# A decoder layer on eight cores: softmax denominators turned into columns by transfers, a written order of work, and the mask as a one-row product

## What was changed

Denominators: "den" of the first seven pairs becomes four products with 32 columns of ones, each over 256 columns of the sums; ScalarE copies 128x256 of them in turned order, and a transfer of 128 times 8 numbers brings them into columns, one number for each query. VectorE takes the reciprocal of 128x8 numbers. "norm" goes; "wo" reads the values as they came from "pv", each head with its 64 rows into a bank of its own, and "res" multiplies by the reciprocal and adds, in eight operations of 128x128. The last pair had this form already, with its denominators made as columns by TensorE; it gets its copy from PSUM in two halves, and other banks.

The list: `AHEAD_OF_TILE` says for each `st` tile what stands ahead of it, and `BEHIND_LAST` what follows.

The mask: a product of one row of ones with the mask row (bfloat16, 2^120 for the largest float) starts each bank of cross-attention scores, and the scores accumulate on it; VectorE's addition of the mask goes, and "max" and "rel" read PSUM.

```diff
+AHEAD_OF_TILE = {
...
+    (2, 3): "sq 4 2, add 5, sq 4 3, sum 1",
+    (3, 0): "hi 5, pv 0 1",
+    (3, 1): "sum 2",
+    (3, 2): "lo 5, pv 0 2, pv 0 3, pvout 0, sq 5 0, m 4, sq 5 1",
+    (3, 3): "den 0, wo 0, sq 5 2, denout 0",
+    (4, 0): "sq 5 3",
+    (4, 1): "proj 6 0, sq 6 0, hi1 5, m 5",
+    (4, 2): "sq 6 1, swap 6 0, rc 0",
+    (4, 3): "res 0, sq 6 2, pv 1 0, sq 6 3",
...
+}
+BEHIND_LAST = ("den 6, wo 6, denout 6, rc 6, sum 15, pv 7 0, pv 7 1, pv 7 2, pv 7 3, den 7, wo 7 0, wo 7 1, res 6, pvout 7, "
+               "rc 7, res 7 0, res 7 1")
 def attention_plan():
...
+    plan = []
+    for n in range(H):
         for t in range(QT):
...
+            if (n, t) in AHEAD_OF_TILE:
+                plan += entries(AHEAD_OF_TILE[n, t])
+            plan.append(("st", n, t))
+    return plan + entries(BEHIND_LAST)
 # SyncE's queue
+                elif e[0] == "denout":
+                    sp.wait_ge(a_dens, e[1] + 1)
+                    sp.dma_start(dcols[:].rearrange("q j t -> q (j t)"),
+                                 dsb[0:P:32, 0:2 * P].rearrange("i (m n) -> i m n", m=32)).then_inc(a_dcols, 16)
 # TensorE, den
-                    for j in range(2):
-                        ins = nc.tensor.matmul(mb[HD * j:HD * j + HD, :], ones[:], psums[:, (2 * p + j) % 4], start=True, stop=True)
+                    sums = psums[:, 2 * (p % 2):2 * (p % 2) + 2].rearrange("k j (t q) -> k (j t) q", t=QT)
+                    for n in range(4):
+                        ins = nc.tensor.matmul(mb[32 * n:32 * n + 32, 0:2 * P], ones[:, 0:32], sums[:, :, 32 * n:32 * n + 32], start=True, stop=True)
 # TensorE, wo
-                            ins = nc.tensor.matmul(mb[:, t * P:(t + 1) * P], onorm[:, p % 2, t * P:(t + 1) * P], wos[:, p],
-                                                   start=True, stop=True)
+                            for j in range(2):
+                                rows = slice(HD * j, HD * j + HD)
+                                ins = nc.tensor.matmul(mb[j][:, t * P:(t + 1) * P], otsb[rows, p % 2, t * P:(t + 1) * P], wos[rows, p],
+                                                       start=True, stop=True)
 # TensorE, cross-attention scores
+                        for half in range(2):
+                            nc.tensor.matmul(STB[half][:], onesb[0:1, :], maskb[0:1].unsqueeze(1).broadcast_to([1, 2 * XH, S2]),
+                                             start=True, stop=False)
 # VectorE, rc, norm, res
-                        nc.vector.reciprocal(rden[:, cols], dsb[:, cols]).then_inc(a_rc, 1)
+                    nc.vector.reciprocal(rlast[:, k].rearrange("p j t -> p (j t)"), src).then_inc(a_rc, 1)
-                    nc.vector.tensor_tensor(onorm[:, p % 2], otsb[:, p % 2], rden[:], ALU.mult).then_inc(a_norm, 1)
-                        nc.vector.tensor_tensor(res, arrived(("wo", p))[:], res, ALU.add).then_inc(a_mfree[turn(("wo", p))[0]], 1)
+                        for j in range(2):
+                            for t in range(QT):
...
+                                ins = nc.vector.scalar_tensor_tensor(out=xres[:, t], in0=mb[j][:, t * P:(t + 1) * P],
+                                                                     scalar=rlast[:, k, j, t:t + 1], in1=xres[:, t], op0=ALU.mult, op1=ALU.add)
 # VectorE, cross-attention
-                    nc.vector.tensor_tensor(flat(xs), STB[f][:].rearrange("p (n s) -> p n s", s=S2),
-                                            maskb[:].unsqueeze(1).broadcast_to([P, 2 * XH, S2]), ALU.add).then_inc(x_masked, 1)
```

More of the change, by code:

```diff
@@ L31 @@
 EPS = 1e-5
-BIG = float(np.finfo(np.float32).max)
+BIG = 2.0 ** 120
 AUX = 64
@@ L66, in job_of @@
     return JOBS.index(("q", g, p))
-AHEAD = 3
-LATE = 2
 ROWS_PE = 1
 LATER_AT = 6
-LARGE_AT = 5
-def attention_plan():
[L87 to L142, removed]
-        for t in range(QT):
[L144 to L157, removed]
@@ new lines, with entries @@
+AHEAD_OF_TILE = {
[63 rows of a table added]
+}
+BEHIND_LAST = ("den 6, wo 6, denout 6, rc 6, sum 15, pv 7 0, pv 7 1, pv 7 2, pv 7 3, den 7, wo 7 0, wo 7 1, res 6, pvout 7, "
+               "rc 7, res 7 0, res 7 1")
+def attention_plan():
+    def entries(text):
+        return [(e.split()[0], *map(int, e.split()[1:])) for e in text.split(", ")]
+    plan = []
+    for n in range(H):
+        for t in range(QT):
+            if (n, t) in AHEAD_OF_TILE:
+                plan += entries(AHEAD_OF_TILE[n, t])
+            plan.append(("st", n, t))
+    return plan + entries(BEHIND_LAST)
@@ L160 @@
 PLAN = attention_plan()
 TURNS = [e for e in PLAN if e[0] in ("v", "prep") or e[0] == "proj" and e[1] not in EARLY or e[:1] + e[2:] == ("wo",)
-         or e[0] == "den" and e[1] < PAIRS - 2]
+         or e[0] == "den" and e[1] < PAIRS - 1]
 def turn(e):
@@ L247, in decoder_kernel @@
         auxk, auxq = psums[:, 0], psums[0:4 * KV, 0:G]
-        rden, rlast = sb("rden", [P, L]), sb("rlast", [P, QT, 2])
+        rden, rlast = sb("rden", [P, L]), sb("rlast", [P, 2, 2, QT])
+        dcols = sb("dcols", [P, 2, QT])
         onorm = sb("onorm", [P, 2, L])
@@ L261, in decoder_kernel @@
         mask8 = sb("mask8", [P, S2], U8)
-        maskf, maskb = sb("maskf", [P, S2]), sb("maskb", [P, S2])
+        maskf, maskb = sb("maskf", [P, S2]), sb("maskb", [P, S2], BF16)
         xs = rope_c[:, 0:2].rearrange("p a l -> p (a l)").rearrange("p (t h s) -> p t h s", t=QT, h=XH)
@@ L301, in den_bank @@
         def den_bank(p):
-            return MISC[turn(("den", p))[0]] if p < PAIRS - 2 else ROWB
+            return MISC[turn(("den", p))[0]] if p < PAIRS - 1 else MAXB[0]
         s_x = [sem(f"s_x{half}") for half in range(2)]
@@ L320, in decoder_kernel @@
         a_sq, a_mx, a_m, a_mrow = sem("a_sq"), sem("a_mx"), sem("a_m"), sem("a_mrow")
+        a_dcols = sem("a_dcols")
         a_mdma = [sem(f"a_mdma{n}") for n in range(2)]
@@ L326, in decoder_kernel @@
         x_tp, x_xT, x_s, x_exp, x_p = (sem(f"x_{n}") for n in ("tp", "xT", "s", "exp", "p"))
-        x_mask, x_masked, x_max, x_sum, x_rc = (sem(f"x_{n}") for n in ("mask", "masked", "max", "sum", "rc"))
+        x_mask, x_max, x_sum, x_rc = (sem(f"x_{n}") for n in ("mask", "max", "sum", "rc"))
         x_rel = sem("x_rel")
@@ L347, in early_bank, with last_banks @@
             return STB[turned] if i == 1 else OUTB
+        def last_banks(half):
+            return ((MAXB[1], STB[1]), (OUTB, STB[0]))[half]
         def score_bank(g, t):
@@ L592, in attention @@
                     pe.wait_ge(a_psum, 2 * p + 2)
-                    if p < PAIRS - 2:
+                    if p < PAIRS - 1:
                         mb, done = take(e), a_misc[turn(e)[0]]
                     else:
[L596 to L601, removed]
-                            for j in range(2):
-                                ins = nc.tensor.matmul(mb[:, 2 * t + j:2 * t + j + 1], psums[:, (2 * p + j) % 4, t * P:(t + 1) * P],
+                        pe.wait_ge(a_mx, LAST_EXP)
+                        for j in range(2):
+                            for t in range(QT):
+                                ins = nc.tensor.matmul(den_bank(p)[:, QT * j + t:QT * j + t + 1], psums[:, (2 * p + j) % 4, t * P:(t + 1) * P],
                                                        ones[:, 0:1], start=True, stop=True)
-                        ins.then_inc(done, 1)
+                        ins.then_inc(a_den, 1)
                         return
-                    for j in range(2):
-                        ins = nc.tensor.matmul(mb[HD * j:HD * j + HD, :], ones[:], psums[:, (2 * p + j) % 4], start=True, stop=True)
+                    sums = psums[:, 2 * (p % 2):2 * (p % 2) + 2].rearrange("k j (t q) -> k (j t) q", t=QT)
+                    for n in range(4):
+                        ins = nc.tensor.matmul(mb[32 * n:32 * n + 32, 0:2 * P], ones[:, 0:32], sums[:, :, 32 * n:32 * n + 32], start=True, stop=True)
                     ins.then_inc(done, 1)
@@ L612, in attention @@
                     if len(e) == 2:
-                        pe.wait_ge(a_norm, p + 1)
+                        pe.wait_ge(a_outs, p + 1)
                         pe.wait_ge(s_wo, 16)
-                        mb = take(e)
+                        if p == 0:
+                            pe.wait_ge(a_mrow, ROWS_PE)
+                        else:
+                            pe.wait_ge(a_mfree[turn(("wo", p - 1))[0]], frees(("wo", p - 1)))
+                        mb = (ROWB, take(e))
                         for t in range(QT):
-                            ins = nc.tensor.matmul(mb[:, t * P:(t + 1) * P], onorm[:, p % 2, t * P:(t + 1) * P], wos[:, p],
-                                                   start=True, stop=True)
+                            for j in range(2):
+                                rows = slice(HD * j, HD * j + HD)
+                                ins = nc.tensor.matmul(mb[j][:, t * P:(t + 1) * P], otsb[rows, p % 2, t * P:(t + 1) * P], wos[rows, p],
```

(100 more changed lines are left out.)

## The program it belongs to

```python
x = x + attn(layernorm(x), Wq, Wk, Wv, Wo)            # 16 heads of 64, 4 key heads, rotary, position bias
x = x + xattn(layernorm(x), ctx_768, mask, ...)       # 8 heads over 32 context rows, masked
x = x + ffn_block(layernorm(x), ...)                  # 16 heads of 8, then a gated choice of 1 of 8 experts

# attn, per sequence (512 x 128)
a = softmax(q @ k.T / 8 + slope * (key_pos - query_pos))
out = (a @ v).reshape(l, 16 * 64) @ Wo
# xattn
sim = where(mask, q @ k.T / 8, -3.4e38); out = softmax(sim) @ v @ W_o + b_o
```

## Where the time went without the edit

| what | value |
|---|---|
| time, median of 3 | 209.36 us (208.23 to 209.44) |
| the profiled execution | 207.44 us, span 205.7 us |
| spans of the cores | 204.2 to 205.7 us |
| granted TensorE clock | 0.982 to 1.0 |
| TensorE busy | 189.2 us (92%) |
| VectorE busy | 149.9 us (73%) |
| ScalarE busy | 108.7 us (53%) |
| GpSimd busy | 105.3 us (51%) |

### Its profile

How to read it: one execution, slowest core, us unless ns; L and a number is a source line. 1 busy time by engine, 2 the same in 40 slices (tenths; PEclk the granted TensorE clock), 3 DMA queues, 4 the chain that set the end, 5 groups by cost and what they waited for, 6 DMA issues and landing times. The chain is left out here.

```text
span 205.7 us, 3423 instructions; the slowest of 8 cores (204.2 to 205.7 us)
## 1 busy us (share of the span) xinstructions
PE 189.2 (92%) x1251; PEld 124.4 (60%) x1251; DVE 149.9 (73%) x272; ACT 108.7 (53%) x194; POOL 105.3 (51%) x87
## 2 busy tenths in 40 slices
PE   7968989999999899999999999988889899987994
PEld 7745767645556446554564635666877444476993
DVE  2678858887899979979889788387786886027224
ACT  2369787778976584565452444442306376840020
POOL 7312977589469765875777575726031960000000
PEclk9999999999999999999999999999999999999999
DMA  4984164651336853836652000000000000000000
GB/s 87 257 222 114 33 148 104 158 128 32 102 102 156 204 137 70 226 103 164 154 107 66 0 7 0 0 0 3 0 3 0 0 0 3 0 3 0 3 2 13
DMA packets 10957, 14.97 MB, mean 73 GB/s; under 512 B 4187, under 2 KB 5467, under 8 KB 10908
## 3 DMA queue, kind: packets, MB, share of 16 engines
q1 hardware_dynamic: 10940, 14.75, 29.7%
HBM read 8.36 MB, written 0.07 MB: 41 GB/s over the span
## 5 line engine op out<-in xcount | busy, mean ns | idle before, releaser
L1225 ACT ACTIVATE probs<-bank 128x512 f32<-128x512 f32 x64 | 37.5, 601 | 28.3 <-PE bank L579 27.6
L1345 POOL TENSOR_TENSOR psums<-psums,probs 128x512 f32<-128x512 f32 x32 | 45.0, 1406 | 8.9 <-ACT probs L1225 7.0
L943 DVE TENSOR_REDUCE mneg<-bank 128x1 fp32r<-128x512 f32 x64 | 42.1, 673 | 10.2 <-PE bank L547 9.6
L547 PE MATMUL bank<-khaux,qaux 96*128 96x512 f32 x64 | 29.2, 464 | 3.2 <-DMA qaux<-qhi 1.0
L586 PE MATMUL bank<-probs,vst 128*64 128x512 f32 x128 | 31.0, 605 | 0.0
L578 PE MATMUL bank<-qaux,khaux 97*128 97x512 f32 x64 | 28.6, 446 | 0.5 <-ACT probs L1225 0.5
L640 PE MATMUL bank<-onesb 128*128 128x128 bf16 x378 | 27.4, 231 | 1.5 <-DVE onesb L852 1.1
L640 PEld LDWEIGHTS bank<-onesb 128*128 128x128 bf16 x378 | 24.6, 105 | 3.7 <-DVE onesb L852 1.1
L1345 POOL TENSOR_TENSOR psums<-probs 128x512 f32<-128x512 f32 x16 | 20.4, 1275 | 11.3 <-ACT probs L1225 11.3
L547 PEld LDWEIGHTS bank<-khaux,qaux 96*128 96x128 f32 x64 | 19.6, 309 | 10.9 <-DVE mneg L943 5.7
L579 PE MATMUL bank<-qfull,klohi 128*128 128x512 f32 x64 | 25.5, 399 | 0.0
(11 more groups left out here) (196 smaller groups left out, 303.2 us busy)
## 6 DMA issues: line engine op xcount, KB each, us to landing
qfull<-qhi SPq DMA_DIRECT2D x16, 128.0 KB, 2.5
qfull<-qlo SPq DMA_DIRECT2D x16, 128.0 KB, 2.4
warena<-in_w SPq DMA_DIRECT2D x4, 512.0 KB, 4.4
w2s<-in_w SPq DMA_DIRECT2D x4, 512.0 KB, 4.6
qaux<-qhi SPq DMA_DIRECT2D x15, 128.0 KB, 2.3
cossin<-in_cos_sin SPq DMA_DIRECT2D x1, 512.0 KB, 7.6
warena<-in_rest_w SPq DMA_DIRECT2D x1, 512.0 KB, 9.3
prepw<-in_prep_w SPq DMA_DIRECT2D x1, 512.0 KB, 11.1
```

What stands on the lines that cost most here:

```text
L547: nc.tensor.matmul(MAXB[t % 2][:], qaux[0:MROW, u].rearrange("k (q t) -> k t q", t=QT)[:, t], khaux[0:MROW, g], start=True, stop=True).the ...
L943: nc.vector.tensor_reduce(mneg[:, n % 2, t:t + 1], MAXB[t % 2][:], AX.X, ALU.max, negate=True).then_inc(a_mx, 1)
L1225: nc.scalar.activation(probs[:, n % 4, t], STB[t % 2][:], ACT.Exp, scale=HD ** -0.5).then_inc(a_exp, 1)
L1345: ins = nc.gpsimd.tensor_tensor(sums, probs[:, n % 4, 0] if t == 1 else sums, probs[:, n % 4, t], ALU.add)
```

## Expected

It took TensorE alone to set self-attention's pace once VectorE was relieved. 5 us from self-attention, less 0.5 us given back, plus 1.3 us from cross-attention, made about 6 us: 203.3 us, range 199.5 to 207.0 us.

## Measured

New time over old: 1.0113, so slower.

The changed kernel took 211.74 us (median of 4, 210.99 to 212.62), the kernel before 209.4 us beside it: a ratio of 1.0113, with a 95% interval of 1.0079 to 1.0148. It is slower by about 1%. The profiled execution took 212.62 us.

What follows compares the result with a forecast made beforehand.

Steps and rivals of the forecast that it cites:

- The freed VectorE returns 2.5 us of TensorE's short waits: Self-attention: with VectorE's load at about four fifths, TensorE alone sets the pace and regains perhaps 2.5 us of short waits.
- VectorE's load: Self-attention: 35.3 us of VectorE work replaced by about 15 us, so some 18 to 20 us net go.
- The denominators save 2.5 us of TensorE: Self-attention: each pair's denominators on TensorE fall from 1.08 to an estimated 0.7 us, 2.5 us less over seven pairs.
- the projections, forecast at the same cost: Self-attention on TensorE: the projection by 64 rows should cost the same as before.
- 0.5 us given back behind the last tile: End of self-attention: the seventh pair's denominators, moved behind the last tile, give back 0.5 us of the gain.
- Cross-attention gives 1.3 us: Cross-attention, VectorE on the path without a gap: two mask additions of 0.69 us go, about 1.3 us less.
- The way to a slower kernel: SyncE's in-order queue: denominator transfers waiting for ScalarE delay rows of maxima; 15 us lost, about 218 us; slower: 0.04.

## Review

### Why the prediction was wrong

The changed kernel was slower by 1.1% because the written order puts 512 KB pieces of later weights into SyncE's queue ahead of 2 KB rows of maxima that TensorE needs soon for its next score product. On the slowest core the rows landed in 3.1 us in the median and 6.9 us at worst, against 2.0 and 3.9 us before. On the eight cores TensorE paused for 0.7 to 3.3 us ahead of head 9 (of 16, counted from 0), the longer the later its row of maxima landed, and on the four cores with the longest pauses it then ran for some us at a lowered clock (0.73 in one 4 us window of the slowest core). Two runs show it from both sides. With only those nine transfers moved, each right behind a row, the changed kernel went from a ratio of 1.0113 to 0.9974. With only the nine transfers of the kernel before moved to the heads where the written order has them, that kernel went to 1.0206. The Trainium skill, page "DMA: Bandwidth & Descriptors", section "Two DMAs through the same engine are not ordered", says that within one queue of one transfer engine descriptors start in order. The late landing of rows behind pieces agrees with it: the row of head 9 landed in 5.2 us on the slowest core, and in 2.8 us on every core once no piece stood close ahead of it.

The prediction expected 203.3 us: 5 us less in self-attention (half from the denominators, half from TensorE's waits on VectorE), 0.5 us of it given back, and 1.3 us less in cross-attention. These terms make 5.8 us, or 203.6 us; it rounded them to 6. The step that failed for the sign is the one it did not take: it put the written order at nothing, and the places of the nine pieces in that order cost 1.4% (1.0113 against 0.9974), about 2.9 us. Of the missing gain, the largest term that failed is the 2.5 us that a freed VectorE was to return. Step by step:

- **"The freed VectorE returns 2.5 us of TensorE's short waits": wrong.** Before, VectorE was busy 19 of 20 us beside TensorE, and this was read as each holding the other. With the wide reciprocals of the kernel before cut to 8 columns and the rest of the factors left at one, VectorE's busy time fell from 149.9 to 131.3 us on one core and the ratio was 0.9992 (0.9963 to 1.0021). VectorE's load did fall about as forecast, from 149.9 to 133.0 us on the slowest core of each kernel, and TensorE got nothing back for it.
- **"The denominators save 2.5 us of TensorE": right in itself, spent in part by the written order.** The step went from 1.08 to 0.64 us. But the products with the values grew, and the projections, forecast at the same cost, took 0.3 us more. Groups of TensorE on core 6, which kept its full clock in self-attention in both profiles, up to 135 us, before and after (L586 and L601 are the products with the values, L617 and L635 the projections, L608 and L620 the denominators):

```profile
L586 PE MATMUL bank<-probs,vst 128*64 128x512 f32 x128 | 31.0, 605 | 0.0
...
L617 PE MATMUL bank<-wos,onorm 128*128 128x128 f32 x56 | 7.8, 282 | 0.0
L608 PE MATMUL bank<-psums,ones 128*64 128x512 f32 x28 | 7.5, 614 | 0.0
```

```profile
L601 PE MATMUL bank<-probs,vst 128*64 128x512 f32 x128 | 32.8, 611 | 0.0
...
L635 PE MATMUL bank<-wos,otsb 64*128 64x128 f32 x112 | 8.1, 285 | 0.0
...
L620 PE MATMUL bank<-psums,ones 128*32 128x256 f32 x56 | 4.5, 391 | 0.0
```

  The three together went from 46.3 to 45.4 us: 0.9 us, not 2.5. The written order runs the products with the values in smaller groups (a group of four records takes 1.08 us, one of eight 1.94 us), and the prediction put this at nothing. With the new forms in the old order, its last steps moved apart, the products with the values took 30.8 us and the three together 43.4 us, 2.9 us less than before. The whole stretch from the first exponential of self-attention to the end of the last, with TensorE's busy time as the third number: before (core 6), after (core 6), and the new forms in the old order (core 2), all at full clock:

```profile
22.87:125.98 103.11, 100.16 (x429) 58.26 (x431) 89.23 (x124) 66.26 (x120) 72.59 (x55) 1.00 0.44 108
```

```profile
23.39:126.14 102.75, 99.36 (x504) 56.84 (x505) 71.85 (x139) 67.28 (x121) 71.46 (x55) 1.00 0.44 109
```

```profile
22.88:123.25 100.37, 97.49 (x503) 58.06 (x505) 72.01 (x139) 65.83 (x120) 71.56 (x54) 1.00 0.45 112
```

  In the old order the stretch lost 2.7 us, all of it busy time of TensorE (one denominator step, 0.64 us, moved behind the last tile), while TensorE's idle time stayed at 2.9 us. So the denominators did give what was forecast, and the 17 us taken off VectorE gave nothing here either.
- **"0.5 us given back behind the last tile": right.** From the start of the last exponentials to the end of the last addition core 6 took 10.1 us before and 10.6 us after.
- **"Cross-attention gives 1.3 us": right in kind, a little large.** From VectorE's first work on the scores to the start of its second residual addition it was 10.2 us before (core 4) and 9.2 us after (core 6), about 1.0 us.
- **The way to a slower kernel: the right queue, the wrong passenger.** It was to be the denominators' transfers that hold up the rows. SyncE did wait 27.1 us for ScalarE's copies of them on core 4. But with the new denominators, projections and additions in the old order (the last steps moved apart) the ratio was 0.9972, so these transfers alone don't make the loss. In that run three of the eight cores waited 1.0 us for one row that stood behind operands and such a transfer; which of the two held it is not shown.

What stays open: without the misplaced pieces both variants stand level with the kernel before, although the mean core gained 2.3 us (old order) or 1.6 us (written order, 204.2 against 205.8 us). Single cores start their exponentials late, and the slowest of eight sets the time: in the profile of the new forms in the old order the first exponential came at 22.7 to 26.8 us, and the two cores that started last (26.6 and 26.8 us) had the longest spans, 206.0 and 205.0 us, where the one at 22.9 us had 201.1 us. In the kernel before with its reciprocals cut to 8 columns the longest core (208.5 us) also started last, at 26.1 us. With each piece behind a row it is another thing: the longest core (207.7 us) started at 23.8 us, but it alone still paused for 1.6 us ahead of head 9, with a clock of 0.71 in the 4 us behind the pause. No run took this apart.

### What to carry to other kernels

When transfers share one queue, write down for every small one that is waited for what stands ahead of it; a list that orders the compute engines orders the queue as well. A busy share near full on two engines doesn't say that both are limits: take most of the work off one of them for a run and see. And ask of a new order what it does to the groups of the limiting engine, not only what its operations cost.

### What was not expected of the hardware

- A 2 KB row landed in 7.3 us instead of 2.0 us where two 512 KB pieces had been issued 1.1 and 2.8 us ahead of it (changed kernel, one piece each head, core 2).
- A pause of TensorE can cost more than itself: around and after one of 2.4 us (kernel before, nine transfers moved) the clock of two windows of 4 us was 0.64 and 0.51 on one core. Two other cores of that run paused for 2.2 and 2.4 us and kept their full clock.
- Projections with 64 rows for each head, two beside one another, took 1.16 us for 16 records, where 8 records with 128 rows took 1.05 to 1.16 us: twice the number of records at nearly the same time.
